# A transformer layer on one core: first stages reordered, unread products on TensorE, projection in two steps

### What does this kernel compute?

```python
def attn(x):                       # 16 heads of 16 channels
    q = x @ q_w.T + q_b
    xd = conv1d(x, conv_w, stride=2, padding=1, groups=C) + conv_b   # 2048 positions
    k = xd @ k_w.T + k_b
    v = xd @ v_w.T + v_b
    att = softmax((q @ k.T) / sqrt(D))          # per head, 4096 x 2048
    return (att @ v) @ out_w.T + out_b

def F(x):                          # 256 -> 1024 -> 256, ternary weights
    h = bitlinear(x, w_fc) + gate * (x @ v.T @ fast_b.T @ u.T)
    r = maximum(h, 0.0)
    return bitlinear(r * r, w_proj)

x = x + attn(layernorm(x))
x = x + F(layernorm(x))
```

### What was edited?

There are four parts.

1. The start. Slice 0 is loaded in two halves, and the constants are loaded in another order, each group with a semaphore of its own. Slice 0 is normalised by VectorE and ScalarE, slice 1 by ScalarE (six tiles) and GpSimd (two). The stages of the slices are in another order on each engine, the values among them.
2. TensorE multiplies the identity by itself 12, 4 and 12 times into a bank whose content nobody reads.
3. In each chunk but the last, the two halves of the projection are in two steps instead of one, and the small addition of epsilon goes to GpSimd.
4. In the last chunk each half of the rows is normalised by VectorE and ScalarE, one tile each, and the last products are split into upper and lower ones.

```diff
-        prologue = [*turns[0], ("q", 0), *turns[1], *key_uses[0], *sel_uses[0], *turns[2], *key_uses[1],
-                    *sel_uses[1], *turns[3], *key_uses[2], *sel_uses[2], *key_uses[3], *sel_uses[3],
-                    *value_uses[0], *value_uses[1], *value_uses[2], ("place", 0), *value_uses[3], ("low",)]
+        prologue = [*turns[0], ("q", 0), *turns[1], *key_uses[0], *sel_uses[0], *value_uses[0], *turns[2], *key_uses[1],
+                    *sel_uses[1], *turns[3], *key_uses[2], *sel_uses[2], value_uses[1][0], *key_uses[3], *sel_uses[3],
+                    value_uses[1][1], *value_uses[2], ("place", 0), *value_uses[3], ("low",)]
+        ACT_TILES = ((1, 3, 5, 7), (0, 1, 3, 4, 5, 7), (1, 3, 5, 7), (1, 3, 5, 7))
+        DVE_TILES = ((0, 2, 4, 6), (), (), ())
+        POOL_TILES = ((), (2, 6), (0, 2, 4, 6), (0, 2, 4, 6))
...
-        TAIL_GROUPS = ((0, 1), (2, 3), (), (5, 6), (7, 8), (9, 10), (11, 12), (13, 14), (15,), (16,))
+        TAIL_GROUPS = ((0, 1), (2,), (3,), (5, 6), (7, 8), (9, 10), (11, 12), (13, 14), (15,), (16,))
...
+            def keep_busy(n):
+                for _ in range(n):
+                    e.matmul(wide[1][:, 0:P], ident[:, :], ident[:, :])
             early = 0
+            e.wait_ge(s_ident, 16)
+            keep_busy(12)
             turn_half(0, 0)
             turn_half(0, 1)
+            keep_busy(4)
             queries_of(0)
+            keep_busy(12)
             turn_half(1, 0)
             turn_half(1, 1)
             keys_of(0, 0)
             keys_of(0, 1)
             place_keys(0)
+            for pair in range(2):
+                values_of(0, pair)
             for h in range(2):
                 turn_half(2, h)
-                early = max_scores(early, early + 4)
+            early = max_scores(early, early + 4)
...
             place_keys(1)
+            early = max_scores(early, early + 4)
...
             place_keys(2)
+            values_of(1, 0)
             for c in range(KC):
                 keys_of(3, c)
+                early = max_scores(early, early + 8 - 4 * c)
+            place_keys(3)
+            early = max_scores(early, early + 4)
+            for s, pair in ((1, 1), (2, 0), (2, 1)):
+                values_of(s, pair)
                 early = max_scores(early, early + 4)
-            place_keys(3)
-            for s in range(3):
-                for pair in range(2):
-                    values_of(s, pair)
-                    early = max_scores(early, early + 4)
-            early = max_scores(early, early + 4)
+            early = max_scores(early, 2 * BLOCK_UNITS)
             place_max(0)
...
-                if f >= LATE_LAG:
+                if LATE_LAG <= f < FT + LATE_LAG - 1:
                     e.wait_ge(s_lower_late, f - LATE_LAG + 1)
...
+            e.wait_ge(s_upper_late, FT)
+            for q in range(QT):
+                e.matmul(banks[USE["n", LAST, q][0]][:, 0:C], hidden[:, 0, FT - 1, q * P:(q + 1) * P], w2[:, FT - 1, :],
+                         start=False, stop=False)
+            e.wait_ge(s_lower_late, FT)
+            for q in range(QT):
+                i = USE["n", LAST, q][0]
+                e.matmul(banks[i][:, 0:C], hidden[:, 1, FT - 1, q * P:(q + 1) * P], w2[:, FT - 1, :],
+                         start=False, stop=True).then_inc(s_filled[i], 1)
...
+            def stats_of_half(h):
+                e.wait_ge((s_x[0], s_x_second)[h], 16)
+                layer_norm_stats(h, [xs[0][:, t, :] for t in range(h * QT, (h + 1) * QT)], h * QT)
+            def normalise_half(h):
+                at = slice(h * QT, (h + 1) * QT)
+                e.wait_ge(s_rstd, h + 1)
+                e.scalar_tensor_tensor(out=shift[:, at], in0=meanvar[:, at, 0], scalar=-1.0, in1=rstd[:, at],
+                                       op0=ALU.mult, op1=ALU.mult).then_inc(s_shift, 1)
+                for t in DVE_TILES[0][2 * h:2 * h + 2]:
+                    tokens = xs[0][:, t, :]
+                    e.tensor_scalar(tokens, tokens, meanvar[:, t, 0:1], rstd[:, t:t + 1], ALU.subtract, ALU.mult) \
+                        .then_inc(s_xn_dve, 1)
...
             def normalise_late(h):
                 e.wait_ge(s_rstd, norm_group(LAST, h) + 1)
-                for q in range(HT * h, HT * (h + 1)):
-                    e.tensor_scalar(x2_late[:, q, :], x1_late[:, q, :], meanvar[:, q, 0:1], rstd[:, q:q + 1],
-                                    ALU.subtract, ALU.mult).then_inc(s_rows2, 1)
+                q = HT * h
+                at = slice(q + 1, q + HT)
+                e.scalar_tensor_tensor(out=shift[:, at], in0=meanvar[:, at, 0], scalar=-1.0, in1=rstd[:, at],
+                                       op0=ALU.mult, op1=ALU.mult).then_inc(s_shift, 1)
+                e.tensor_scalar(x2_late[:, q, :], x1_late[:, q, :], meanvar[:, q, 0:1], rstd[:, q:q + 1],
+                                ALU.subtract, ALU.mult).then_inc(s_rows2, 1)
...
-            stats_of_slice(0)
-            e.wait_ge(s_const, 9 * 16)
+            for h in range(2):
+                stats_of_half(h)
+            for h in range(2):
+                normalise_half(h)
+            e.wait_ge(s_qw, 2 * 16)
...
             stats_of_slice(1)
-            stats_of_slice(2)
             lower_queries(0)
             convolve(0)
-            stats_of_slice(3)
+            stats_of_slice(2)
             lower_keys(0)
             convolve(1)
-            reduce_max(0, 6)
+            stats_of_slice(3)
+            reduce_max(0, 2)
             lower_keys(1)
-            reduce_max(6, 14)
+            reduce_max(2, 12)
             lower_keys(2)
-            reduce_max(14, 18)
+            reduce_max(12, 18)
             lower_keys(3)
             reduce_max(18, BLOCK_UNITS)
...
+            def normalise_late(h):
+                e.wait_ge(s_shift, norm_group(0, 0) + h + 1)
+                q = HT * h + 1
+                e.activation(x2_late[:, q, :], x1_late[:, q, :], ACT.Identity, bias=shift[:, q:q + 1],
+                             scale=rstd[:, q:q + 1]).then_inc(s_rows2_late, 1)
...
-            normalise_slice(2)
             round_keys(0)
             copy_keys(0)
             place_keys(0)
+            normalise_slice(2)
+            values_of_slice(0, (0, 1))
             turn_slice(2)
-            scale_taps(2)
-            normalise_slice(3)
             round_keys(1)
+            scale_taps(2, 0)
             copy_keys(1)
             place_keys(1)
+            normalise_slice(3)
+            scale_taps(2, 1)
             turn_slice(3)
-            scale_taps(3)
+            scale_taps(3, 0)
             round_keys(2)
             copy_keys(2)
+            scale_taps(3, 1)
             place_keys(2)
+            values_of_slice(1, (0,))
...
-            norm_of_slice(0)
-            normalise_slice(0)
+            for h in range(2):
+                norm(h, h * QT, QT)
             choose_rows()
             norm_of_slice(1)
             normalise_slice(1)
             norm_of_slice(2)
             normalise_slice(2)
+            lower_keys(0)
             norm_of_slice(3)
             normalise_slice(3)
-            lower_keys(0)
-            add_taps(2)
             lower_keys(1)
-            add_taps(3)
+            add_taps(2, 0)
+            add_taps(2, 1)
+            add_value_bias(0)
+            add_taps(3, 0)
             lower_keys(2)
+            add_taps(3, 1)
             lower_keys(3)
-            add_value_bias(0)
...
-            load_slice(0)
-            for dst, src in ((ident[:, :], ident_f), (cw[:, :, :], contraction(conv_w)), (cb[:, :], conv_b),
-                             (kw, contraction(k_wT)), (kb[:, :], k_b),
-                             (vw, contraction(v_wT)), (vb_all[:, :], row_of_all(v_b).broadcast_to([P, C])),
-                             (qw[:, :, :], contraction(q_wT)), (qb[:, :], q_b)):
+            for h in range(2):
+                e.dma_start(xs[0][:, h * QT:(h + 1) * QT, :], rows(x, h)).then_inc((s_x[0], s_x_second)[h], 16)
+                if h == 0:
+                    e.dma_start(ident[:, :], ident_f).then_inc(s_ident, 16)
+            for dst, src in ((qw[:, :, :], contraction(q_wT)), (qb[:, :], q_b)):
+                e.dma_start(dst, src).then_inc(s_qw, 16)
+            load_slice(1)
+            for dst, src in ((cw[:, :, :], contraction(conv_w)), (cb[:, :], conv_b),
+                             (kw, contraction(k_wT)), (kb[:, :], k_b)):
                 e.dma_start(dst, src).then_inc(s_const, 16)
-            for s in range(1, NSC):
-                load_slice(s)
+            load_slice(2)
+            for dst, src in ((vw, contraction(v_wT)), (vb_all[:, :], row_of_all(v_b).broadcast_to([P, C]))):
+                e.dma_start(dst, src).then_inc(s_vw, 16)
+            load_slice(3)
```

More of the change, by code:

```diff
@@ L187, in build_layer @@
         q_parts = nc.dram_tensor("q_parts", [NB // 2, HALVES, P, CH], F32).ap()
+        s_ident = sem("s_ident")
+        s_qw = sem("s_qw")
         s_const = sem("s_const")
```

(67 more changed lines are left out.)

38 lines of the change are left out of this document (19 added, 19 removed).

### Where does the old version spend its time?

How to read it: one execution, slowest core, us unless ns; L and a number is a source line. 1 busy time by engine, 2 the same in 40 slices (tenths; PEclk the granted TensorE clock), 3 DMA queues, 4 the chain that set the end, 5 groups by cost and what they waited for, 6 DMA issues and landing times.

```text
span 1646.7 us, 36680 instructions
## 1 busy us (share of the span) xinstructions
PE 1598.4 (97%) x13686; PEld 693.7 (42%) x13686; DVE 1362.5 (83%) x1414; ACT 1250.3 (76%) x2325; POOL 418.1 (25%) x470
## 2 busy tenths in 40 slices
PE   5989999999999999999999999999999999999998
PEld 3534433444434443344434444344434444344327
DVE  7778888987899789997899879997899879997805
ACT  5546777877787778877787877877787877887893
POOL 8545133035002330025002330025002330024101
PEclk9989999999999999999999999999999999999999
DMA  6711121201001010100102010100101010100000
GB/s 172 138 49 44 61 59 52 47 2 18 17 2 33 2 27 9 34 2 5 30 2 34 2 27 8 34 2 2 33 2 34 2 21 15 34 2 1 2 15 26
DMA packets 34126, 45.34 MB, mean 28 GB/s; under 512 B 5108, under 2 KB 20868, under 8 KB 33940
## 3 DMA queue, kind: packets, MB, share of 16 engines
q1 hardware_dynamic: 33952, 43.00, 11.6%
HBM read 27.68 MB, written 14.68 MB: 26 GB/s over the span
## 4 chain that ended last, share of the span: by engine, by line
PE 91%; DVE 3%; ACT 3%; issue 2%; POOL 1%; DMA 0%; SPq 0%; ACTq 0%; DVEq 0%; POOLq 0%
PE bank L486 33%; PE bank L466 27%; PE wide L447 11%; PE bank L575 6%; PE bank L583 3%; PE bank L425 2%; ACT ring L1053 2%; PE bank L551 2%; DVE maxes L764 2%; PE bank L496 1%; PE bank L413 1%; PE bank L537 1%; POOL ring L1204 1%; PE wide L583 1%; PE bank L457 0%
## 5 line engine op out<-in xcount | busy, mean ns | idle before, releaser
L764 DVE TENSOR_REDUCE maxes<-wide 128x2 f32<-128x1024 f32 x1024 | 1236.0, 1225 | 145.8 <-PE wide L447 145.0
L1053 ACT ACTIVATE ring<-bank 128x512 f32<-128x512 f32 x2010 | 1089.7, 596 | 247.6 <-PE bank L466 147.2
L466 PE MATMUL bank<-queries,keys 50*128 50x512 f32 x2010 | 737.9, 446 | 11.2 <-ACT ring L1053 8.4
L447 PE MATMUL wide<-keys,queries 48*128 48x512 f32 x2048 | 733.5, 447 | 5.5 <-DVE maxes L764 5.5
L486 PE MATMUL bank<-ring,values 128*17 128x256 f32 x7936 | 635.3, 392 | 4.3 <-ACT ring L1053 4.3
L466 PEld LDWEIGHTS bank<-queries,keys 50*128 50x128 f32 x2010 | 304.5, 185 | 448.5 <-ACT ring L1053 324.5
L447 PEld LDWEIGHTS wide<-keys,queries 48*128 48x128 f32 x2048 | 298.2, 185 | 21.0 <-issue 20.9
L486 PEld LDWEIGHTS bank<-ring,values 128*17 128x17 f32 x7936 | 131.5, 95 | 343.9 <-issue 203.6
L1245 POOL TENSOR_SCALAR mparts<-maxs 128x16 fp32r<-128x16 f32 x32 | 6.9, 217 | 466.2 <-DVE maxs L772 466.2
L1323 POOL TENSOR_TENSOR relu<-relu 128x512 f32<-128x512 f32 x56 | 58.4, 1042 | 188.9 <-ACT relu L1108 188.9
L1327 POOL TENSOR_TENSOR hidden<-relu,hidden 128x512 fp32r<-128x512 f32 x56 | 71.9, 1284 | 4.7
(11 more groups left out here) (140 smaller groups left out, 881.0 us busy)
## 6 DMA issues: line engine op xcount, KB each, us to landing
queries<-q_parts SPq DMA_DIRECT2D x96, 128.0 KB, 4.2
q_parts<-xT_lo SPq DMA_DIRECT2D x30, 256.0 KB, 2.0
x<-x SPq DMA_DIRECT2D x7, 512.0 KB, 5.8
out<-x SPq DMA_DIRECT2D x14, 256.0 KB, 2.2
keys<-k_parts SPq DMA_DIRECT2D x24, 128.0 KB, 4.8
ring<-x SPq DMA_DIRECT2D x2, 1024.0 KB, 6.5
x_slice<-x SPq DMA_DIRECT2D x2, 1024.0 KB, 11.2
queries<-mrows SPq DMA_DIRECT2D x128, 4.0 KB
```

The costliest lines, as they stand in the source:

```text
L447: ins = e.matmul(bank[:, half * BANK:(half + 1) * BANK], queries[rows, b % SLOTS, gp, q * P:(q + 1) * P], keys[rows, b % NG * GP + gp, at ...
L466: e.matmul(bank, keys[rows, b % NG * GP + g // 2, kt * P:(kt + 1) * P], queries[rows, b % SLOTS, g // 2, :]).then_inc(s_score, 1)
L764: e.tensor_reduce(maxes[:, b % 2, q, 2 * gp:2 * gp + 2, at], wide[n % 2][:, :].rearrange("p (j n) -> p j n", j=2), AX_X, ALU.max) \
L1053: e.activation(probs[n % RING], banks[USE["s", n][0]], ACT.Exp).then_inc(s_exp, 1)
```

### What were the times without the change?

| | before |
|---|---|
| time, median of 3 | 1650.99 us |
| profiled execution, its own time | 1648.53 us |
| span of the profile | 1646.7 us |
| TensorE (PE) busy | 1598.4 us, 97% |
| VectorE (DVE) busy | 1362.5 us, 83% |
| ScalarE (ACT) busy | 1250.3 us, 76% |
| GpSimd (POOL) busy | 418.1 us, 25% |
| mean granted clock of TensorE | 0.996 |
| PE busy, 0 to 5, 5 to 10, 10 to 15, 20 to 25 us | 0, 0, 0.69, 1.46 us |
| PE busy, 80 to 90 us, and granted clock | 8.03 us, 0.84 |
| PE busy, 1620 to 1630 us | 8.54 us |

### What was predicted before the run?

TensorE, busy nine tenths and more of the loop, was taken as the bound, with gains where it pauses: start 7, loop 1, end 1, together 9 us, from 1651 to 1642 us, range 1635 to 1648; faster 0.80.

### What happened to the run time?

The edit hardly moved the run time (+0.25%).

| | before | after |
|---|---|---|
| median | 1650.68 us, 12 runs | 1653.5 us, 12 runs |
| lowest to highest | 1645.78 to 1652.92 | 1652.19 to 1657.41 |
| ratio, 95% interval | | 1.0025, 1.0017 to 1.0033 |
| profiled execution, its own time | 1648.53 us | 1655.72 us |
| span of the profile | 1646.7 us | 1653.9 us |

The change made the kernel slower by a quarter of a per cent (the medians alone give 0.17%, the lower end of the interval), where 9 us of gain were forecast. The two profiled executions lie 7.2 us apart, more than the medians do (2.8 us): that of before was one of its quicker ones, that of after one of its slower ones. Their traces show where time went; how much it is on the whole is said by the ratios.

What follows compares the result with a forecast made beforehand.

Steps and rivals of the forecast that it cites:

- What sets the end of the start: Before the loop: 7 us won in sum, 4 to 11, which the loop at its fixed pace hands on.
- Values that were to fill idle time: Slice 0's values, about 4 us of TensorE, fill time in which maxima aren't ready; part of it comes back.
- When VectorE starts: Start: with slice 3's statistics in front, VectorE's maxima begin only 1 to 2 us sooner; 38 units follow, 45 us in all.
- The pause at the transpose: Start: TensorE's tighter queue may lose the pause after which eight products took 3.43 us, where 1.99 is the fast figure.
- The first microseconds: Start: first product at 9 us instead of 14.31, slice 1's last turn near 20.5 instead of 25.43; 5 us won.
- The unread products: Start, on TensorE: little expected from the unread products themselves; no size given.
- The loop and the end: Loop: 1 us from half a projection per step; end: 0.7 us from split tiles, 0.3 from upper products going first.
- The way to the other side: VectorE's maxima end the start (1 us won), projection pauses 0.5 us in each of seven chunks: 1652 us; slower 0.04.

Runs made afterwards that it cites:

- run 38: Not a follow-up run: in "run 38 units of 1.2 us" it is a verb, for VectorE's 38 units of maxima, forecast at 45 us in all.

### Why was the prediction wrong?

**What sets the end of the start.** The prediction let TensorE's work decide and took the reordering as a gain of 7 us. The main cause of the loss is that VectorE's row maxima set it, and the new order of stages starts them later and feeds them worse. With the earlier order of stages put back on all engines, and every other part of the change kept, the kernel ran at 0.9974 of the kernel before (0.9963 to 0.9985), where the full change ran at 1.0025 (1.0017 to 1.0033). The order costs 8.4 us; all else together earns 4.3, and in its trace 3.6 us of that are won by the first product of the feed-forward weights.

**Values that were to fill idle time.** This is the step that failed. The prediction said that the values of slice 0 fill time in which the maxima aren't ready yet, and counted the gain on TensorE as one at the end of the start. The values stand ahead of the first score products, 3.72 us of TensorE, and those are what VectorE's first unit needs. Moved there in the kernel with the earlier order, with the last 12 score products in one stretch, they made VectorE wait 3.94 us for its first unit, moved it from 33.76 to 37.06 us, and raised the ratio from 0.9974 to 1.0003. By the end of block 0's maxima 0.85 of the 3.3 us had come back; the rest had not, for there TensorE waits for VectorE.

**When VectorE starts.** The prediction had it start the maxima 1 to 2 us sooner and then run 38 units of 1.2 us. In the profiled execution it started 1.55 us later, at 37.43 us, and took 53.0 us to the end of block 0's maxima instead of 49.6, since its waits grew from 10.3 to 13.7 us; the longest, 5.55 us, lies where TensorE places keys and makes values and keys with no score product between. In two other executions of the same stages it started at 36.13 and 36.16 us, still not sooner than before (35.88). Two stages hold the first unit at about that time: the statistics of slice 3, which VectorE now takes directly ahead of it, and the values on TensorE. With the statistics moved forward VectorE waited 2.62 us for TensorE and began at 36.97. That VectorE's 38 units cost 45 us was said, but the sum did not use it, and the waits between them weren't counted.

**The pause at the transpose.** The prediction hoped to lose a pause there and with it the slow values behind it (3.43 us). There was hardly one to lose: the kernel before waited 0.38 us. The change made one: the transpose of block 0's maxima follows its last score product, and TensorE waits 2.63 us for combining and splitting. With four more score products in front of the transpose the pause was gone, the values behind it still took 3.41 us, and the ratio was 1.0014 (1.0004 to 1.0024), perhaps a gain of 1.8 us, though the intervals overlap.

**What isn't settled.** That the order costs 0.51% is shown; how that divides is not. Taken one at a time, early values cost 0.29% and late statistics of slice 3 cost 0.23% in the earlier order, and the pause at the transpose 0.11% in the changed one, together more than the whole; and the statistics, moved forward in the changed order, gave nothing back (1.0032), so the prices don't add. What makes the wait of 5.55 us is open. It did not go with values late again (5.02 us, ratio 1.0041, but that kernel delayed the transpose), nor with early statistics (5.34 us), nor with the earlier order on ScalarE and GpSimd as well (5.97 us, 1.0084).

A rival that no run tests is the granted clock. From VectorE's first unit to block 0's combined maxima its mean was 0.94 in the trace of the changed kernel, and 1.00 before and with the earlier order put back. In the changed kernel the keys of slices 2 and 3 took 3.43 and 3.27 us for four products, where 1.98 is full speed, and neither the kernel before nor the one with the earlier order put back has such a stretch among block 0's units (with late statistics in the earlier order there is one, 3.78 us). In one execution where the former ran at full speed, VectorE's wait behind it was 0.90 us instead of 2.36, so about 1.5 of the 3.4 us of added waits hang on the clock in that one place. Whether the new order brings the low clock about, or the execution does, isn't shown.

**The first microseconds.** The mechanism was right, the size less so. Less work on GpSimd was to bring slice 1's last turn 5 us forward. The first turn came at 10.18 us, not 9, and slice 1's last turn at 22.35, not 20.5: two tiles on GpSimd took 3.20 us where 2.8 were counted, and the small product and sign change in front of them took 0.73 and 0.75 us where they had taken 0.21 and 0.25. So 3 us were won there, not 5.

**The unread products.** Little was expected, and nothing is what they bring: without them the ratio is 1.0026 (1.0015 to 1.0037). They do raise the clock: the first eight turns took 1.07 us behind them, and 1.94 in the kernel before; without them the first sixteen took 3.65 us. The Trainium skill, in "TensorE: Matmul & The Clock Gate", Part 1, "What's actually happening", says that the throttled state is the default and activity releases it; the trace agrees with that for these turns. But TensorE waits for ScalarE and GpSimd right afterwards, with or without them.

**The loop and the end.** In the loop 1 us was forecast, for a shorter block of other work between VectorE's maxima, and none is seen: it took 1488.59 us before and 1488.91 after, between the same two products. But over the traces of all ten kernels the loop took 1487.88 to 1492.39 us, so a gain of 1 us could not be told from one trace each. At the end 1 us was forecast and 0.4 measured. From the loop's last product to the first of the widening took 16.63 us before and 15.88 after, the 0.75 us that the split of the tiles over two engines was to bring. From there to the scaling of the last rows took 18.53 us before and 18.89 after, where 0.3 us of gain were expected of putting the last upper products ahead of the lower half. TensorE's last product ended 19.2 us behind the first of the widening in both, so that saved nothing on TensorE; VectorE began the last rows 0.66 us ahead of that end before and 0.32 after. All upper products now stand ahead of all lower ones, so the first tile of rows is complete later; that this makes the difference is argued, not tested.

**The way to the other side** was named in the prediction: VectorE's maxima, not TensorE, set the end of the start, 1652 us. That was the right mechanism with the wrong price: it still had 1 us won in the start, where time was lost, and its other half, a pause in each of seven chunks, does not show in the loop's time. The prediction gave slower 0.04 and a time within 0.3% of before, where its 1652 us and the measured 1.0025 both lie, 0.16, though from the first unit to the end of the 38th the kernel before takes 59.7 us, of which the units are 45.

### What carries over to other kernels?

When two engines work in step, first find which of them has the longer queue from here to the end of the stage; an idle slot on the other one may be filled only with work that does not stand ahead of what that engine waits for. Count the waits between its pieces, not only the pieces: here block 0's units stayed at 37 us and the waits between them grew by 3.4 in the trace. An order of stages is one object over all engines; to put it back on ScalarE and GpSimd alone cost 0.5% more, so test it whole, and then take single stages out of the order that works. And before a shift of 2 us between two traces is read as the work of an edit, look at a second execution of the same stages: here two lay 2.6 us apart.

### What did the runs show of the hardware that was not expected?

TensorE's granted clock fell while it was still at work, in step with VectorE. In the kernel with four score products more ahead of the transpose, two score products took 0.50 us at 84.60 us and 0.80 us from 85.73 on, with waits of 0.63 and 0.34 us between them; the granted clock was 1.00 up to 85.20 and 0.50 from 85.73 to 91.00, full speed being 2.4 GHz and half of it 1.2 GHz. The values behind them took 3.41 us where 1.99 is the fast figure. The same values took 3.43 us in the kernel before and 3.20 after the change, with waits of 0.38 and 2.63 us ahead of the transpose in front of them. So the drop here needed no long pause. Not every such stretch ends in one: in the kernel before, VectorE paced score products at 37.25 and 38.38 us (waits of 0.16 and 0.64 us), and the keys behind them took 1.98 us, full speed.

VectorE was slower beside GpSimd's two-input work. In the last rows one tile took VectorE 0.41 us alone and 0.85 us while GpSimd added rows. Two steps of the second convolution took 2.84 us where GpSimd's subtraction of 1.27 us fell into them, in all three traces in which it did; in three others of the same stages GpSimd's subtraction came later, and they took 1.75, although GpSimd normalised tiles all the while. The Trainium skill, in "GPSIMD Engine Reference", "1. Specifications", lists GpSimd's SBUF interfaces as shared with VectorE, with contention where VectorE reads two SBUF inputs or works in a two-port mode; the trace agrees for the convolution's steps, which read two SBUF inputs, and no row shows the mode in which the tile was normalised. No run here took GpSimd's part away to show it alone.
